# Attention inside a two-layer kernel: the next batch's rows loaded in two halves around the shift rows, the second burst of weighted sums and the ones-step issued together, the reciprocals one step earlier

### What is the reference?

```python
h = _sln(hidden, w, ln_g, ln_b, Wg, bg, Wb, bb)
qkv = (h @ Wqkv.T + bqkv).reshape(B, N, num_heads, hd, 3)
q, k, v = (jnp.moveaxis(qkv[..., i], 2, 1) for i in range(3))
energy = jnp.einsum('bhqd,bhkd->bhqk', q, k)
att = jax.nn.softmax(energy, axis=-1) / D ** 0.5
out = jnp.einsum('bhqk,bhkd->bhqd', att, v)
out = jnp.moveaxis(out, 1, 2).reshape(B, N, D) @ Wp.T + bp
h1 = out + hidden
return _sln(h1, w, ln_g, ln_b, Wg, bg, Wb, bb) + h1
```

### Which lines change?

Five things move; no arithmetic is added or removed. (1) The load of the next batch's transposed rows, four transfers of 512 KB each (two column halves of `hh` and `hl`), was issued by ScalarE as one block after slot 9 of group 1. Now its first half stays there, and the second half is issued after slot 11, behind the shift row that is sent at slot 11. (2) The second burst of weighted sums moves from slot 2 to slot 3. (3) The denominators (the ones-step) move from slot 4 to slot 3, right behind that burst. (4) The reciprocals move from slots 5 to 8 to slots 4 to 7, and the quotients from slot 9 to slot 8. (5) ScalarE's `output_hi` of two groups moves from slot 10 to slot 9.

```diff
--- before.py
+++ after.py
@@ -1133,12 +1133,12 @@
 
         @block.scalar
         def _(act):
-            def load_t(b):
+            def load_t(b, parts):
 
                 if not first(b):
                     act.wait_ge(s["k_ready"], 4 * b)
                     act.wait_ge(s["v_ready"], 4 * b)
-                for part in range(2):
+                for part in parts:
                     two = slice(2 * part, 2 * part + 2)
                     for k, dst in enumerate((hh, hl)):
                         act.dma_start(dst[:, two, :].bitcast(F32),
@@ -1243,7 +1243,7 @@
                         if slot == 8 and (c < 2 or more):
                             project(*ahead(b, c, 2), 1)
                         if slot == 9 and c == 1:
-                            load_t(b + 1) if more else load_last(b)
+                            load_t(b + 1, (0,)) if more else load_last(b)
                         if later:
                             if slot == 15 and c == 1:
                                 load_h(b - 1, 2)
@@ -1256,7 +1256,9 @@
                         if slot == 11:
                             if c < 3 or more:
                                 shift_hi(*ahead(b, c, 1), 0)
-                        if slot == 10:
+                        if slot == 11 and c == 1 and more:
+                            load_t(b + 1, (1,))
+                        if slot == 9:
                             if c == 0 and later:
                                 output_hi(b - 1, 3)
                             if c == 3:
@@ -1271,7 +1273,7 @@
                         if slot == 14 and c == 2:
                             output_hi(b, 1)
 
-            load_t(0)
+            load_t(0, (0, 1))
             load_h(0, 0)
             load_h(0, 1)
             act.wait_ge(s["ld_c"], 16)
@@ -1384,14 +1386,14 @@
                             lo_part(*ahead(b, c, 2), 0)
                         if slot == 3:
                             shift_lo(b, c, 1)
-                        if 5 <= slot < 9 and former:
-                            reciprocals(*former, slot - 5)
+                        if 4 <= slot < 8 and former:
+                            reciprocals(*former, slot - 4)
+                        if slot == 8 and former:
+                            quotients(*former)
                         if slot == 12 and (c < 3 or more):
                             shift_lo(*ahead(b, c, 1), 0)
                         if slot == 9 and (c < 2 or more):
                             lo_part(*ahead(b, c, 2), 1)
-                        if slot == 9 and former:
-                            quotients(*former)
 
             dve.wait_ge(s["ld_c"], 16)
             nc.vector.tensor_scalar(bvs, bvs, float(D) ** -0.5, None, ALU.mult).then_inc(s["bv_done"], 1)
@@ -1588,9 +1590,8 @@
                         piece(b, c, slot, more)
                         if slot == 1:
                             shift_t(b, c, 1)
-                        if slot == 2 and former:
+                        if slot == 3 and former:
                             weighted(*former, 1)
-                        if slot == 4 and former:
                             denominators(former[0], former[2])
                         if slot == 10 and following:
                             shift_t(*ahead(b, c, 1), 0)
```

### Where does the old version spend its time?

One profiled execution on the slowest core, in us unless ns is written; L12 is line 12 of the kernel. 1 busy time (PEld: TensorE's weight loads), 2 busy tenths in 40 slices (PEclk: granted clock), 3 DMA queues, 4 the chain that ended last, 5 costly groups with the idle time before them and its releaser, 6 DMA issues.

```text
span 1529.4 us, 19892 instructions
## 1 busy us (share of the span) xinstructions
PE 1317.4 (86%) x5892; PEld 862.7 (56%) x5892; DVE 907.7 (59%) x1472; ACT 616.4 (40%) x1066; POOL 903.5 (59%) x568
## 2 busy tenths in 40 slices
PE   6997799889888830898999999999999999999974
PEld 3645576667666620564565556555565655556532
DVE  3541666577667631456576667667575765766644
ACT  0221323342443222244455545446445544455451
POOL 2002654675477343145578778669588677787793
PEclk9999999999899965798999999999999999999977
DMA  9545222433352145324234343244253243433310
GB/s 299 192 166 140 94 88 87 174 126 138 138 196 93 60 165 220 116 67 114 63 93 128 89 128 101 71 128 119 63 143 105 67 135 94 115 108 90 105 42 28
DMA packets 108787, 179.35 MB, mean 117 GB/s; under 512 B 42913, under 2 KB 52449, under 8 KB 103441
## 3 DMA queue, kind: packets, MB, share of 16 engines
q1 hardware_dynamic: 96576, 143.93, 30.9%
q10 hardware_dynamic: 12112, 34.24, 7.4%
HBM read 81.06 MB, written 46.17 MB: 83 GB/s over the span
## 4 chain that ended last, share of the span: by engine, by line
PE 20%; POOL 17%; DVE 9%; issue 8%; ACT 3%; DMA 2%; SPq 1%; ACTq 1%; POOLq 0%; DVEq 0%
POOL acc L1058 8%; PE a_bank L1480 4%; PE a_bank L1443 4%; DVE rden L1331 4%; POOL acc L1053 3%; PE a_bank L1456 3%; PE a_bank L67 2%; PE a_bank L68 2%; PE a_bank L69 2%; DVE mx L1313 2%; PE a_bank L1491 2%; POOL h L1082 2%; POOL tn L1081 2%; ACT pt L1205 1%; DMA pt<-in_wp_t 1%
## 5 line engine op out<-in xcount | busy, mean ns | idle before, releaser
L1313 DVE TENSOR_REDUCE mx<-a_bank 128x1 f32<-128x512 f32 x512 | 341.4, 673 | 271.8 <-PE a_bank L1456 270.3
L1205 ACT ACTIVATE pt<-a_bank 128x512 f32<-128x512 f32 x512 | 302.0, 597 | 378.7 <-PE a_bank L1443 360.3
L1058 POOL TENSOR_TENSOR acc<-acc,pt 128x1024 f32<-128x1024 f32 x128 | 305.0, 2383 | 18.3 <-ACT pt L1205 9.7
L1443 PE MATMUL a_bank<-sq_stack,sk_stack 98*128 98x512 f32 x512 | 227.0, 446 | 31.9 <-DMA sq_stack<-sht 15.4
L1456 PE MATMUL a_bank<-sk_stack,sq_stack 96*128 96x512 f32 x512 | 219.6, 432 | 20.2 <-DVE mx L1313 19.8
L1053 POOL TENSOR_TENSOR acc<-pt 128x1024 f32<-128x1024 f32 x64 | 152.8, 2387 | 117.6 <-PE a_bank L1491 78.7
L1443 PEld LDWEIGHTS a_bank<-sq_stack,sk_stack 98*128 98x128 f32 x512 | 98.2, 192 | 158.5 <-issue 95.6
L811 PE MATMUL g_bank<-m,sf 128*128 128x320 f32 x512 | 147.5, 432 | 1.9 <-issue 1.9
L1456 PEld LDWEIGHTS a_bank<-sk_stack,sq_stack 96*128 96x128 f32 x512 | 99.6, 195 | 67.5 <-DVE mx L1313 54.5
L1331 DVE RECIPROCAL rden<-a_bank 128x128 f32<-128x128 f32 x128 | 119.8, 940 | 21.5 <-PE a_bank L1491 21.5
L67 PE MATMUL a_bank<-hh,wqkh 128*128 128x512 f32 x256 | 103.9, 406 | 30.1 <-DVE wqkl L1401 30.0
(11 more groups left out here) (166 smaller groups left out, 2498.1 us busy)
## 6 DMA issues: line engine op xcount, KB each, us to landing
sq_stack<-qh SPq DMA_DIRECT2D x256, 64.0 KB, 2.0
sk_stack<-kh SPq DMA_DIRECT2D x256, 64.0 KB, 2.1
m_rows<-mout SPq DMA_DIRECT2D x8, 1280.0 KB, 5.0
m<-m_rows SPq DMA_DIRECT2D x8, 1280.0 KB, 5.7
xraw<-in_x_t SPq DMA_DIRECT2D x8, 1024.0 KB, 7.6
xn<-in_x SPq DMA_DIRECT2D x8, 1024.0 KB, 7.4
h_rows<-xn ACTq DMA_DIRECT2D x8, 1024.0 KB, 3.9
t_rows<-houth SPq DMA_DIRECT2D x8, 1024.0 KB, 7.9
```

The costliest lines, as they stand in the source:

```text
L1058: nc.gpsimd.tensor_tensor(acc[:, two, :], acc[:, two, :], pt[:, step + 1, two, :], ALU.add).then_inc(s["sum_done"], 1)
L1205: nc.scalar.activation(pt[:, i, 2 * half + k, :], bank[:, k, :], ACT.Exp).then_inc(s["exp_done"], 1)
L1313: nc.vector.reduce_max(mx[:, half, k, n:n + 1], bank[:, 2 + e % 2, :], AX).then_inc(s["emax_done"], 1)
L1443: nc.tensor.matmul(bank[:, k, :], sk[0:3 * DH + 2, c % 2, j, i * P:(i + 1) * P], sq[0:3 * DH + 2, c % 2, j, :], start=True, stop=True).the ...
```

### What were the times without the change?

| | |
|---|---|
| time, median of 3 runs | 1535.47 us (1534.55 to 1535.77) |
| the profiled execution's own time | 1531.31 us |
| its span | 1529.4 us |
| TensorE matmul busy | 1317.4 us (86%) |
| VectorE busy | 907.7 us (59%) |
| GpSimd busy | 903.5 us (59%) |
| ScalarE busy | 616.4 us (40%) |

### What was expected?

TensorE, over 90% busy in nearly every slice, was taken to set the pace in the attention part. Terms of 11 + 6 + 5 - 9 gave about 13 us gained, so 1522 us, within 1508 to 1534 us.

### What happened to the run time?

Change in run time: -1.5%.

The changed kernel takes 1511.47 us (median of four runs, 1510.98 to 1516.47) against 1535.62 us for the kernel before beside it. The ratio is 0.9851, with a 95% interval of 0.983 to 0.9872: about 24 us, 1.5% faster.

What follows compares the result with a forecast made beforehand.

Steps and rivals of the forecast that it cites:

- The moved reciprocals: Attention slots 4 to 8: reciprocals off the quotients' slot and less in slot 5; 5 of VectorE's 19.8 us hold returns.
- The split load: Start of group 2: TensorE's 2.1 us shift-row wait in seven batches goes, less 0.5 us new wait; about 11 us gained.
- How the shift row came free: Load queue before group 2: with only half the load ahead of it, the shift row should land in time.
- Burst and ones-step joined: Slot 3: burst and ones-step together save one return to full-height matmuls, 0.19 us times 31, at most 6 us.
- one return to full-height matmuls: First score after a burst: 0.43 us against 0.24 us for an ordinary one, so 0.19 us saved each time.
- GpSimd's sum holds the ones-step that comes one slot earlier: Group 3: TensorE waits for GpSimd's last sum, 1.2 us for eight batches, 9 us lost.
- The strongest way to the other side: Second half of load stops TensorE as long as the shift row did, GpSimd's sums hold more groups: about 1541 us.

### Why was the prediction right on the direction and wrong in two of its terms?

The forecast was 1522 us with a range of 1508 to 1534 us; the kernel took 1511.47 us, near the lower end. The direction held, the gain was 24 us where 13 us were forecast, and it came mostly from another place.

Two measures are used here. The attention part is taken from its first ones-step (the matmuls that turn GpSimd's sums into denominators) to its last: 813.62 us before, 797.07 us after, in the two profiled executions. A stretch goes from one ones-step to the next; there are four in a batch, one for each group of heads. All of the gain lies in the stretches from group 3 to group 0 (26.47 to 25.02 us) and from group 0 to group 1 (26.23 to 24.82 us).

The main cause of the gain is that ScalarE no longer holds TensorE up for so long while it stands for the quotients. In groups 3 and 0, ScalarE's `output_hi` follows the exponential of its slot directly. Before the change ScalarE stood 1.97 us there for VectorE's quotient, then spent two operations of 0.72 us on it, and only then did the next exponential; TensorE's transposed score that needs that exponential's bank started 2.21 us after the one ahead of it, where slots without a wait take 1.17 us. The trace of the changed kernel has ScalarE at the same place:

```profile
1051.62 0.72 ACT L1212 ACTIVATE oh<-rden,bcol 128x512 fp32r<-128x512 f32 x1 [1.30 <-DVE rden L1340]
1052.11 0.48 PE L1445 MATMUL a_bank<-sq_stack,sk_stack 98*128 98x512 f32 x1
1053.63 0.50 PE L1445 MATMUL a_bank<-sq_stack,sk_stack 98*128 98x512 f32 x1
```

The wait is 1.30 us and the gap of the scores 1.52 us. Two runs show the cause. With the reciprocals, quotients and `output_hi` put back one slot and the rest of the change kept, the kernel took 1529.18 us against 1511.47, the attention part took 12.3 us longer (809.40 against 797.07), and the two stretches were 1.10 and 1.08 us longer. With `output_hi` alone moved behind the next exponential in the kernel before, and nothing on VectorE changed, the kernel took 1522.08 us against 1534.4, and the two stretches were 0.91 and 0.86 us shorter. The rest of what the two stretches gained, 0.32 and 0.34 us, came with the burst joined to the ones-step alone. The Trainium skill, "Trainium Architecture — The Big Picture", section "Inside one NeuronCore", says that each engine runs its own instruction stream and is tied to the others by semaphores alone; the trace agrees, for one wait in ScalarE's stream held an exponential, ready much earlier, that had no tie to the quotient.

The kernel before shows this in its chain of waits, in the same batch and about 10 us behind the part that was read for the forecast (start, us, what):

```profile
1063.39 0.61 DVE rden L1338
1064.02 0.73 ACT oh L1212
...
1065.40 0.58 ACT pt L1205
```

Point by point:

- **The moved reciprocals, taken as 5 us: mis-sized, and by a wrong route.** The prediction looked only at TensorE's direct wait for VectorE's row maxima (19.8 us, now 11.6). The move of reciprocals, quotients and `output_hi` together is worth 12 us in the trace and 18 us by the medians. Where no `output_hi` stands at that slot, in group 1, putting them back cost 0.12 us from the ones-step to the next burst; in groups 3 and 0 it cost 1.16 and 1.11 us. And with `output_hi` alone moved, the direct wait stayed at 19.2 us while the kernel gained 12 us. VectorE's crowded slots alone are thus the small part.
- **The split load, taken as 11 us: the stall went, much of its worth did not come.** TensorE's 15.4 us of waits for the shift row fell to 2.8 us. Those 2.8 us are a stall at the start of the attention part that stands in every kernel here, whether the load is whole or halved; the forecast counted it with the seven of the batches, which had 1.8 us each and not 2.1, so that its own sum gives about 9 us. And with the stall gone VectorE stood for the next residual tile, 17.0 us instead of 8.2. That tile is loaded into a buffer whose store is issued behind the shift row of SyncE's queue; the store took 6.5 us to land while the second half of the load ran (issued at 1002.64, the tile's load behind it at 1009.30 us). The store was as slow before (6.27 us beside the whole load, in the same batch); TensorE's stall had covered it. TensorE's ones-step then waits for VectorE's next shift row (9.3 us in all, 1.1 before). The stretch into group 2 stayed at 28 us (27.69 to 28.09). With the load put back whole the shift-row wait was 20.9 us, and the attention part took only 0.95 us longer; by the ratios (0.9897 against 0.9851) it cost 7 us, and the split alone gained 2 to 11 us. Issuing the store earlier, 4.6 us ahead of SyncE's shift row instead of 1.0 us behind it, removed VectorE's wait (17.0 to 0.8 us) and took 13 us off the attention part in the profiled execution, which shows what had swallowed the gain; two of its four executions took 1512 and 1517 us all the same. About 1.1 us of idle time of TensorE is left in each batch at slot 0 of group 2, ahead of its transposed scores; the trace names no releaser (9.1 us in eight places), and which wait it is stays open.
- **The clock, which the forecast does not name.** The stall for the shift row also brought TensorE's clock down at times. With the load whole, in four kernels, the granted clock fell to 1.2 GHz during that stall or within 2 us of its end in 11 of 24 stretches from group 1 to group 2 (in the kernel before 1 of 6, which took 29.32 us where the next took 27.21); with the load in halves, in four other kernels, in none of 24. How much of the gain by the medians this is was not measured.
- **How the shift row came free: right.** The row was behind 2 MB of the same queue before and behind 1 MB after, and its seven stalls went. The Trainium skill, "DMA: Bandwidth & Descriptors", section "Queues, rings and completion order", says that each DMA engine consumes the descriptors of one ring in order, and takes turns between the queues packet by packet. The trace fits both: the 4 KB row was late behind the whole load on its own queue and in time behind half of it, and the 256 KB store on the other queue, whose median landing is 2.2 us, took 6.5 us beside the second half. That the turns go packet by packet no run here shows.
- **Burst and ones-step joined, at most 6 us: right in kind, too small.** Joined alone in the kernel before, they gained 8 us by the medians (1526.21 against 1534.4), and 0.32 and 0.34 us in the two stretches without a load, where the prediction counted only the 0.19 us of one return to full-height matmuls. Which parts make up the other 0.14 us was not taken apart.
- **GpSimd's sum holds the ones-step that comes one slot earlier, 9 us lost: right in kind, 7 us in size.** TensorE's wait for it rose by 6.9 us (7.2 to 14.1), nearly all of it in group 3 (at most 0.22 us in each of batches 1 to 6 before, 1.29 to 1.40 us after). The stretch into group 3 is unchanged at 25.99 us.
- **The strongest way to the other side, that the second half of the load stops TensorE for as long as the shift row did, did not come.** No wait of TensorE for the loaded rows stands in the trace after the change.

That the forecast came within 11 us of the measured time is partly luck: what it booked for the split was mostly brought by ScalarE's wait. About 2 us of the difference between the two traces lie ahead of the attention part, in unchanged code.

### What carries over to other kernels?

Follow a late operand through every engine that stands for it: an engine at 40% busy, whose wait for a side result stands in its program ahead of the next step of the main loop, can hold the bottleneck engine more than the producer does directly. Here moving that side operation one step later gave half the gain of the whole change, for one line. When a stall on a transfer is removed, look at the next waits of the same few slots, for here a residual tile needed one slot later took its place; its chain of store and load had been as long before, covered by the stall. Look at the granted clock behind the stall as well, for a stall can cost more than its own length. A ones-step moved ahead pays only where its input is ready; in the group where GpSimd's sum was just in time, TensorE waited 1.29 to 1.40 us for it in batches 1 to 6.

### What did the runs show that was not expected?

Two neighbouring bursts of 128x32 matmuls joined into one saved 0.32 to 0.34 us in the stretches without a load, more than the 0.19 us of one slower first score behind a burst. And the start of the attention part, behind unchanged code, moved between 631.3 and 635.6 us from kernel to kernel, and the granted clock over the span between 0.926 and 0.936; differences of a few us between two profiled spans should therefore be read from stretches inside the changed part.
